# Last feed-forward of a fused four-layer block: batch 0 quantised and transposed within the preceding cross attention, first weights split there, GpSimd subtraction in quarters

### Which function is being tuned?

```python
x = x + _L3_xattn_ref(_layernorm(x), ctx_1024, ctx_1024, 0, mask_SxS2_ff0)   # 32 heads, 512 keys
x = x + _L3_ffn_ref(_layernorm(x), L3_ffn_w_gate, L3_ffn_w_up, L3_ffn_w_down)

def fake_quant(x):                       # 8 bits, one scale per token
    scale = jnp.maximum(jnp.max(jnp.abs(x), axis=-1, keepdims=True) / 127, 1e-8)
    return jnp.clip(jnp.round(x / scale), -128, 127) * scale

def _L3_ffn_ref(hidden_states, w_gate, w_up, w_down):     # 512 -> 1792 -> 512, float32
    xq = fake_quant(hidden_states)
    inter = jax.nn.silu(xq @ w_gate.T) * (xq @ w_up.T)
    return fake_quant(inter) @ w_down.T
```

### What was edited?

Batch 0's tiles are normalised, quantised and transposed during steps 42 to 63 of the cross attention, and the first half of gate/up block 0 is issued before its last product with the values. The first four half splits and the first two subtractions are made there too, in memory that the cross attention doesn't use; every subtraction is now four instructions of a quarter each. Gate/up runs in a new order, `(block, tile)`: the two tiles of batch 0 over blocks 0 and 1, then those of batch 1, then blocks 2 and 3 over all tiles. The parts get eight places in memory (`HOME`), each freed by a stated block (`FREED`), and the splits of the down weights are placed between the blocks; the transposes of the first hidden tile come before the last block.

```diff
+BLOCKS = [(0, 0), (0, 1), (1, 0), (1, 1), (0, 2), (0, 3), (1, 2), (1, 3)]
+BLOCKS += [(blk, t) for blk in (2, 3) for t in range(4)]
+HOME = [0, 1, 2, 3, 4, 5, 0, 1, 2, 3, 6, 7, 0]
+EARLY = [42, 43, 47, 48, 50, 51, 53, 54]
+FREED = {6: BLOCKS.index((0, 3)) + 1, 7: BLOCKS.index((0, 3)) + 1, 8: BLOCKS.index((1, 3)) + 1,
+         9: BLOCKS.index((1, 3)) + 1, 12: len(BLOCKS)}
...
@@ TensorE, cross
+                    if k and j == NJ + 1:
+                        hidden_half(0, 0)
                     if j >= 2:
                         values(j - 2)
...
+                    if k and j == NJ - 3:
+                        pe.wait_ge(*xm_ok(1, 8 * NU))
+                        turn_tile(xn, 0, xq_ok, 0, 0)
+                        turn_tile(xn, 1, xq_ok, 0, 0)
                     keys(j)
...
@@ TensorE, feed3
+            def hidden_half(i, m):
+                blk, t = BLOCKS[i]
+                if m == 0:
+                    pe.wait_ge(*xnT_ok(7, t + 1))
+                    if i >= 2:
+                        pe.wait_ge(*in_ok(0, i - 1))
+                hi_lo = parts(2 * blk + m)
...
-                turn_hidden(0)
+                for i in range(len(BLOCKS)):
+                    if i:
+                        hidden_half(i, 0)
+                    hidden_half(i, 1)
+                    if i == 2:
+                        turn_tile(xn, 2, xq_ok, 0, 0)
+                        turn_tile(xn, 3, xq_ok, 0, 0)
+                    if i == len(BLOCKS) - 2:
+                        turn_hidden(0)
...
@@ ScalarE, cross and feed3
+                    if k and j in (22, 24, 26, 28):
+                        split((j - 22) // 4, (j - 22) // 2 % 2)
+                    if k and j in (NJ - 1, NJ):
+                        quantised(j - NJ + 1)
...
+                after = {0: 4, 3: 5, 6: 6, 7: 7, 8: 8, 9: 9, 10: 10, 11: 11}
+                split(2)
+                split(3)
+                for i, (blk, t) in enumerate(BLOCKS):
...
@@ VectorE, cross
+                def early(j):
+                    t = j % 2
+                    if j < 2:
+                        dve.wait_ge(*xo_ok(1, NU // 4))
+                        step(dve.bn_stats(stats[:, t, :], x[:, t, :]))
+                        dve.bn_aggr(mv[:, t, :], stats[:, t, :]).then_inc(mv_ok.sem, 1)
+                    elif j < 4:
+                        dve.wait_ge(*rstd_ok(7, t + 1))
+                        dve.tensor_scalar(xn[:, t, :], x[:, t, :], mv[:, t, 0:1], rstd[:, t:t + 1],
+                                          ALU.subtract, ALU.mult).then_inc(xn_ok.sem, 1)
+                    elif j < 6:
+                        dve.wait_ge(*xn_ok(7, t + 1))
+                        scaled(0, t, xn[:, t, :])
+                    else:
+                        rounded(0, t, xn[:, t, :], xq_ok)
...
+                    if k and j in EARLY:
+                        early(EARLY.index(j))
...
@@ GpSimd, cross and feed3
+                    if k and 8 <= u < 12:
+                        rest((u - 8) // 2, 2 * (u % 2), 2 * (u % 2) + 2)
+                    if k and u == 11:
+                        root(7, 0)
+                        root(7, 1)
...
+            def rest(i, a, b):
+                n = ITEMS[i][2] // 4
+                if a == 0:
+                    pool.wait_ge(*wc_ok(0, i + 1))
+                for q in range(a, b):
+                    at = slice(q * n, (q + 1) * n)
+                    ins = pool.tensor_tensor(v("wlo%d" % HOME[i])[:, at], v("wraw%d" % (i % WS))[:, at],
+                                             v("whi%d" % HOME[i])[:, at].bitcast(F32), ALU.subtract)
+                if b == 4:
+                    ins.then_inc(wl_ok.sem, 1)
...
             def feed3():
-                norm(7)
...
+                root(7, 2)
+                root(7, 3)
+                for i in range(2, len(ITEMS)):
+                    rest(i, 0, 4)
```

More of the change, by code:

```diff
@@ L185, in sbuf_map @@
                ("mh", [P, QT, 4], F32R)) <= at["ctx"]
[L187 to L190, removed]
+    end = lay(low, ("inter", [P, NT, I3], F32))
+    assert lay(end, ("sil0", [P, W3], F32), ("sil1", [P, W3], F32)) <= at["rden"]
+    end = lay(at["rden"] + QT * 2 * XR * 4, ("xqT", [P, DC, T], F32R))
+    end = lay(end, ("iqT", [P, F3, T], F32R))
+    assert lay(at["iqT"], *[("w%s%d" % (n, i), [P, DC * W3], F32R) for i in (4, 5) for n in ("hi", "lo")]) <= end
+    end = lay(end, *[("w%s%d" % (n, i), [P, DC * W3], F32R) for i in (2, 3) for n in ("hi", "lo")])
+    assert end >= high + half
+    assert lay(end, *[("w%s%d" % (n, i), [P, DC * W3], F32R) for i in (0, 1) for n in ("hi", "lo")]) <= nc.sbuf_usable_end
+    assert lay(at["xn"], ("whi6", [P, 3 * D], F32R)) <= at["xnT"]
+    assert lay(at["xnT"], ("wlo6", [P, 3 * D], F32R)) <= at["ctx"]
+    assert lay(at["mask_q"], ("whi7", [P, 3 * D], F32R), ("wlo7", [P, 3 * D], F32R)) <= at["x"]
     assert lay(mix, ("wraw0", [P, DC * W3], F32), ("wraw1", [P, DC * W3], F32)) <= low
@@ L1009, in mixture, with parts @@
                     experts(t)
-            def feed3():
[L1012 to L1032, removed]
+            def parts(i):
+                pe.wait_ge(*wl_ok(0, i + 1))
+                return [v("whi%d" % HOME[i]), v("wlo%d" % HOME[i])]
+            def hidden_half(i, m):
[5 more added lines that the diff above has]
+                hi_lo = parts(2 * blk + m)
+                for c in range(DC):
+                    for p, w in enumerate(hi_lo):
+                        mm = pe.matmul(ps[:, 2 * m + i % 2, 0:W3], v("xqT")[:, c, t * P:(t + 1) * P],
+                                       w[:, c * W3:(c + 1) * W3], start=(c == 0 and p == 0),
+                                       stop=(c == DC - 1 and p == 1))
+                if m:
+                    mm.then_inc(gu_ok.sem, 1)
+            def feed3():
+                iqT = v("iqT")
                 def turn_hidden(t):
@@ new lines, in split, with quantised @@
+            def split(i, half=None):
+                n = ITEMS[i][2]
+                part = slice(0, n) if half is None else slice(half * n // 2, (half + 1) * n // 2)
+                act.wait_ge(*w_in[i % WS](i // WS, 16))
+                if i in FREED:
+                    act.wait_ge(*gu_ok(0, FREED[i]))
+                ins = act_copy(v("whi%d" % HOME[i])[:, part], v("wraw%d" % (i % WS))[:, part])
+                if half != 0:
+                    ins.then_inc(wc_ok.sem, 1)
+            def quantised(t):
+                act.wait_ge(*tr_ok(7, t + 1))
+                act_copy(v("xqT")[:, :, t * P:(t + 1) * P],
+                         ps[:, 4 + t, :].rearrange("p (c q) -> p c q", c=DC), bias=-MAGIC).then_inc(xnT_ok.sem, 1)
@@ L1406, in feed3, with turned_hidden @@
+            def feed3():
+                def turned_hidden(t):
                     for q in range(4):
@@ L1411, in feed3 @@
                             .then_inc(iT_ok.sem, 1)
+                after = {0: 4, 3: 5, 6: 6, 7: 7, 8: 8, 9: 9, 10: 10, 11: 11}
+                split(2)
+                split(3)
+                for i, (blk, t) in enumerate(BLOCKS):
+                    if i == len(BLOCKS) - 1:
+                        turned_hidden(0)
+                    act.wait_ge(*gu_ok(0, i + 1))
+                    if i >= 2:
+                        act.wait_ge(*in_ok(0, i - 1))
+                    act.activation(v("sil%d" % (i % 2))[:, :], ps[:, i % 2, 0:W3], ACT.Silu,
+                                   scale=v("sc3")[:, 0, t:t + 1]).then_inc(si_ok.sem, 1)
+                    if i == 2:
+                        quantised(2)
+                        quantised(3)
+                    if i in after:
+                        split(after[i])
                 split(12)
+                for t in range(1, NT):
+                    turned_hidden(t)
             rat(0)
@@ L1869, in mixture @@
                     read_weights(1, 0, 3)
-            def feed3():
[L1872 to L1884, removed]
-                norm(7)
-                for t in range(NT):
-                    dve.wait_ge(*xn_ok(7, t + 1))
[L1889 to L1901, removed]
@@ new lines, in _, with scaled, rounded @@
+            sc, inv, tops = v("sc3"), v("isc3"), v("route")[:, 0, :, :]
+            def scaled(m, t, src):
+                step(dve.tensor_reduce(sc[:, m, t:t + 1], tops[:, t, 0:NB3] if m else src, AX.X, ALU.max,
+                                       apply_absolute_value=True))
+                step(dve.tensor_scalar(sc[:, m, t:t + 1], sc[:, m, t:t + 1], 1.0 / QMAX, QEPS, ALU.mult, ALU.max))
+                step(dve.reciprocal(inv[:, m, t:t + 1], sc[:, m, t:t + 1]))
+            def rounded(m, t, src, done):
+                step(dve.tensor_scalar(src, src, inv[:, m, t:t + 1], MAGIC, ALU.mult, ALU.add))
+                dve.tensor_scalar(src, src, MAGIC + QMAX, MAGIC - QMAX - 1, ALU.min, ALU.max).then_inc(done.sem, 1)
@@ new lines, in feed3, with block @@
+            def feed3():
+                inter = v("inter")
+                def block(i):
```

(37 more changed lines are left out.)

### What does the profiler show before the change?

One profiled execution on the slowest core, in us unless ns is written; L12 is line 12 of the kernel. 1 busy time (PEld: TensorE's weight loads), 2 busy tenths in 40 slices (PEclk: granted clock), 3 DMA queues, 4 the chain that ended last, 5 costly groups with the idle time before them and its releaser, 6 DMA issues.

```text
span 883.7 us, 13480 instructions
## 1 busy us (share of the span) xinstructions
PE 729.7 (83%) x5154; PEld 459.9 (52%) x5154; DVE 525.7 (59%) x1246; ACT 426.6 (48%) x596; POOL 230.5 (26%) x351
## 2 busy tenths in 40 slices
PE   4899594579998999997978977457899999379788
PEld 3664372368673444444576445243344444159777
DVE  5565837665366866663577165774676666454671
ACT  3684635346422766664133663511376666434331
POOL 6023303332520101003420521251011001425731
PEclk9855578599996999998987557878799999769989
DMA  9900000400003000000020000000400000024201
GB/s 222 389 6 2 0 1 0 111 1 1 0 1 123 2 2 2 2 1 2 0 85 1 1 0 1 0 1 3 165 2 1 2 1 2 2 82 155 95 1 48
DMA packets 19304, 33.51 MB, mean 38 GB/s; under 512 B 3124, under 2 KB 12744, under 8 KB 18984
## 3 DMA queue, kind: packets, MB, share of 16 engines
q1 hardware_dynamic: 19240, 32.65, 11.7%
HBM read 31.60 MB, written 1.05 MB: 37 GB/s over the span
## 4 chain that ended last, share of the span: by engine, by line
PE 69%; DVE 18%; ACT 5%; POOL 3%; issue 3%; DMA 1%; SPq 0%; DVEq 0%; POOLq 0%; ACTq 0%
PE ps L882 8%; PE ps L870 8%; PE ps L907 6%; PE ps L1029 6%; PE ps L780 4%; PE ps L859 4%; PE ps L893 4%; PE ps L984 3%; PE ps L1051 3%; PE ps L821 2%; PE ps L700 2%; PE ps L613 2%; PE ps L718 2%; DVE u L1615 1%; DVE w L1629 1%
## 5 line engine op out<-in xcount | busy, mean ns | idle before, releaser
L1772 DVE CUSTOM_DVE_ANT_0 junk<-ps,mask_q 128x512 bf16<-128x512 f32 x256 | 166.8, 688 | 75.6 <-PE ps L870 74.6
L1339 ACT ACTIVATE px<-ps 128x1024 f32<-128x1024 f32 x128 | 131.0, 1024 | 50.2 <-PE ps L893 46.4
L485 PE MATMUL ps<-identr,xn 128*128 128x128 f32 x128 | 31.5, 395 | 89.4 <-DVE xn L1441 48.3
L870 PE MATMUL ps<-kx,qt 50*128 50x512 f32 x256 | 80.7, 528 | 5.3 <-DVE qst L1772 4.4
L882 PE MATMUL ps<-mask,ident 128*32 128x512 bf16 x1024 | 80.6, 392 | 0.0
L907 PE MATMUL ps<-px,vx 128*32 128x256 f32 x1024 | 78.0, 381 | 1.1 <-ACT px L1339 1.1
L485 PEld LDWEIGHTS ps<-identr,xn 128*128 128x128 f32 x128 | 21.3, 200 | 99.2 <-DVE xn L1441 53.1
L2058 POOL CAST mh<-qst 128x8 fp32r<-128x8 f32 x32 | 6.9, 216 | 227.0 <-DVE qst L1772 227.0
L2109 POOL TENSOR_TENSOR wlo<-wraw,whi 128x1792 fp32r<-128x1792 f32 (+2 forms) x13 | 50.4, 3900 | 58.3 <-ACT whi L1091 58.3
L893 PE MATMUL ps<-qm,kx 50*128 50x512 f32 x256 | 60.3, 412 | 0.0
L870 PEld LDWEIGHTS ps<-kx,qt 50*128 50x128 f32 x256 | 32.8, 194 | 47.9 <-DVE qst L1772 24.9
(11 more groups left out here) (297 smaller groups left out, 1592.0 us busy)
## 6 DMA issues: line engine op xcount, KB each, us to landing
wraw<-in_wg SPq DMA_DIRECT2D x4, 896.0 KB, 4.8
wraw<-in_wu SPq DMA_DIRECT2D x4, 896.0 KB, 5.8
mw<-in_mw SPq DMA_DIRECT2D x2, 1552.0 KB, 6.4
wraw<-in_wd SPq DMA_DIRECT2D x4, 768.0 KB, 4.5
gq<-in_gq SPq DMA_DIRECT2D x4, 688.0 KB, 15.2
uq<-in_uq SPq DMA_DIRECT2D x4, 688.0 KB, 18.4
dq<-in_dq SPq DMA_DIRECT2D x3, 768.0 KB, 21.7
mst<-in_maskT SPq DMA_DIRECT2D x4, 512.0 KB, 10.9
```

Of the source, the lines that this page charges most:

```text
L485: mm = pe.transpose(ps[:, 4 + t, c * P:(c + 1) * P], src[:, t, c * P:(c + 1) * P], ident)
L870: pe.matmul(ps[:, 4 + h, :], v("qt%d" % (u % 2))[rows(h), p * S + qt * P:p * S + (qt + 1) * P], kx[rows(h), gp, b * S2:(b + 1) * S2], star ...
L1339: act.activation(v("px%d" % (j % 4))[:, :, :], ps[:, bank:bank + 2, :], ACT.Exp)\
L1772: dve.tensor_tensor_reduce(v("junk")[:, h, :], ps[:, 4 + h, :], v("mask_q")[:, qt, :], 1.0, -3.0e38, ALU.add, ALU.max, qst[:, b * QT + qt, ...
```

### How fast was the old version?

| | |
|---|---|
| median of 3 runs | 876.39 us (874.1 to 881.02) |
| profiled execution, its own time | 885.45 us |
| its span | 883.7 us |
| TensorE matmuls busy | 729.7 us (83%) |
| VectorE busy | 525.7 us (59%) |
| ScalarE busy | 426.6 us (48%) |
| GpSimd busy | 230.5 us (26%) |
| chain of waits, shares | TensorE 69%, VectorE 18%, ScalarE 5%, GpSimd 3% |

### Did it help?

The edit saved 2.7% of the run time.

The changed kernel takes 857.63 us (median of 4 runs, 851.98 to 858.02) against 876.68 us of the kernel before (4 runs): 19.05 us less. The ratio on record for these runs is 0.973, 95% interval 0.9694 to 0.9766; it is not the quotient of the two medians, which is 0.978 and lies just outside. The profiled execution took 851.98 us, its span 850.3 us.

What follows compares the result with a forecast made beforehand. TensorE was taken to set the end, its worst loss the 24 us gap before gate/up. A gain of 27 us less 4 to 5 us charged to the cross attention gave 22 us net: 854 us, range 846 to 863.

Steps and rivals of the forecast that it cites:

- The gap and its remainder: Between the cross attention's last transposes and gate/up: 24 us before; two blocks ready at about 758, the third ending at 777.
- The end: From the third gate/up block to the down projection: thirteen blocks reach 821, down entered near 824 instead of 850.8.
- the locked quantisation of the hidden tiles: Before the down projection: hidden-tile quantisation held up by GpSimd subtractions, claimed off the path by about 824; no separate size.
- the late down weights: Before the down projection: waiting for its weights, claimed off the path by about 824; no separate size.
- The charge for the cross attention: Inserted VectorE, ScalarE and GpSimd work (some 7, 5 and 8 us) mostly fits idle time there; cost 4 to 5 us.
- The sum: Whole kernel: 27 us gained up to the down projection, less 4 to 5 us in the cross attention; net 22 us.
- The rival: Cross attention chain lengthened 20 us, hidden tiles' last four blocks some 14 us; about 883 us; no chance of its own.

### Why was the prediction right?

The forecast was 854 us with 846 to 863; it came to 857.63. The largest part of the gain, 9.3 of the 21.3 us that the traces show, has one cause: two chains behind the cross attention, VectorE's quantisation of the token tiles and GpSimd's subtractions for the weights' low parts, ended at nearly the same time, and the change moved half of both into the cross attention, where they cost 2.6 us. Measured from a fixed instruction in the last cross attention to the end, the kernel went from 225.4 to 204.0 us. With batch 0's quantisation put back behind the cross attention the stretch was 213.2 us, with the first weights' splits put back 212.9, with both put back 213.3. So 9.3 of the 21.3 us need both parts at once, and neither part is worth anything without the other.

- **The gap and its remainder: right in time, half right in what held it.** The forecast said that two blocks would fill the start and that the third would wait for two GpSimd subtractions, those of its own weights, to end 16.8 us behind the last output transposes (777 against 760.2). It ended 17.5 us behind them. But TensorE's long wait, 5.52 us ahead of the block's first half, was ended by VectorE, whose multiply of the first block's result comes behind the quantisation of a tile; GpSimd's last quarter cost 0.49 us more, ahead of the second half. The forecast had VectorE's work merely "beside them"; that the time came out is in part luck, since the two engines ended within 1 us of each other.
- **The end: right in direction, one step wrong.** The forecast put the first down product 63.8 us behind the last output transposes; it came at 67.3. The step that failed is "the locked quantisation of the hidden tiles ... gone from the path". The first hidden tile's multiply still ran beside subtractions, took 5.62 us instead of 1.15, and TensorE stood 3.05 us for it ahead of the last block. With whole subtractions in place of the quarters this multiply took 3.10 us, so the quarters don't cure it here: in both it ended 0.95 us behind GpSimd's run of subtractions. The other half of that sentence, the late down weights, held: with the old order of the end the stretch was 6.05 us longer, because GpSimd then finished the down weights late (TensorE waited 2.75 us for the last of them).
- **The charge for the cross attention: too large.** 4 to 5 us were charged. From that instruction, the cast of the maxima of unit 4 of 16, to the same of unit 15 the trace shows 90.87 us against 90.49, 0.4 us. With only the weights inserted it was 90.46, so that 9 us of GpSimd quarters (eight, of 1.14 us in the mean) and 3.8 us of ScalarE half splits (four of 0.95) cost nothing there, and the 0.4 us are the batch's. From unit 15's cast to the end of the last output transposes it is 13.6 us against 11.4; into this went 1.0 us of transposes and 1.8 us of products that the feed-forward no longer has to do.
- **The sum.** The two misses have opposite signs: 23.2 us between the last output transposes and the down projection, where the forecast had 27, and 2.6 us of cost in the cross attention, where it had 4 to 5. With 0.7 us won behind the first down product that gives 21.3 us; the medians differ by 19.05, the interval of the ratio on record is 20.5 to 26.8 us of 876.68. The forecast's net gain was 22.
- **What the forecast left out: how the terms hang together.** It gave the early work the whole gain. With nothing early, 12.0 us remained in the traces. The quarters alone on the kernel before gave 1.5 us, a ratio of 0.9979 (0.9946 to 1.0012); taken out of the changed kernel they cost 2.55 us, and the new end costs 6.05. These three parts, each measured by undoing it, make 17.9 of 21.3 us. What is left, 3.4 us, was not isolated; the new block order, which lets products start when two tiles are turned and not four, is what else the change does at this place. In the kernel before, the transposes of the second and the fourth tile began at 778.50 and 782.43, so an estimate of what it can bring to the first product is 3.9 us; no run tried it alone. And such parts needn't add up, as the pair shows.

The rival (883 us) had two halves. That every inserted piece lands on the cross attention's chain, 20 us, fell with the 2.6 us that it cost. That the hidden tiles' quantisation still meets subtractions, some 14 us, was true of the first tile, at 3.05 us of TensorE's time.

The change used quarters against the blocking of VectorE. The Trainium skill, page "SBUF — State Buffer", section "SBUF: two separate sides", says that VectorE and GpSimd share a pair of ports as an exclusive lock, held for the whole instruction; VectorE takes it for an instruction in a two-port mode or with two SBUF inputs. The 512-wide steps agree with such a lock, though no trace shows their mode: 4.17 us beside a whole subtraction, 1.2 us (1212 and 1234 ns) beside quarters, 0.48 and 0.43 us with none. The 5.62 us of the 1792-wide step beside quarters don't follow from it, as the last section shows.

### What carries over to other kernels?

When a stage's first product needs two things from two engines, read the chain of waits for the engine that ends last, and then look when the other one ends: if they are close, moving either one forward can buy nothing, as here, where only both together did. Work for engines with slack can go into a stage set by another engine at a small price: some 20 us of it cost 2.6 us here. That its pieces must be short against the slack, with nothing in the chain waiting behind them, is likely but was not varied. Cutting an instruction into quarters to shorten a blocking made the cutting engine slower here (4.5 to 4.7 against 4.06 us), so it pays little where that engine is next in the chain, as on the kernel before (1.5 us). And the last row of the chain ahead of a wait needn't be what most of the wait was for: look at the idle time before each of the waiting engine's own rows.

### What did the runs show of the hardware?

In the changed kernel back-to-back quarters didn't let a wide VectorE step in, and in another they did. VectorE and GpSimd rows of the changed kernel's timeline, 799 to 826 us:

```profile
798.67 10.76 POOL L2183 TENSOR_TENSOR wlo<-wraw,whi 128x384 fp32r<-128x384 f32 x11
...
804.76 5.62 DVE L1935 TENSOR_SCALAR inter<-inter,isc 128x1792 f32<-128x1792 f32 x1
...
813.37 1.15 DVE L1935 TENSOR_SCALAR inter<-inter,isc 128x1792 f32<-128x1792 f32 x1
```

The first step begins while the eleven quarters run, and ends at 810.38, 0.95 us after the last of them (809.43); at least four instruction boundaries of GpSimd went by. Narrow steps (512 wide) got through within one quarter. The three kernels with early work put back, and the one with whole subtractions, show the same: the step took 5.62, 5.67, 5.25 and 3.10 us, and ended 0.95 or 0.96 us behind GpSimd's run each time. But width alone isn't the reason. With the old order of the end, the same step on the four hidden tiles took 1.37 to 1.89 us beside sixteen such quarters (VectorE and GpSimd rows of that timeline):

```profile
810.22 22.29 POOL L2182 TENSOR_TENSOR wlo<-wraw,whi 128x384 fp32r<-128x384 f32 x16 [10.29 <-ACT whi L1117]
810.81 1.37 DVE L1934 TENSOR_SCALAR inter<-inter,isc 128x1792 f32<-128x1792 f32 x1
...
815.88 1.89 DVE L1934 TENSOR_SCALAR inter<-inter,isc 128x1792 f32<-128x1792 f32 x1
```

There the first step began 0.59 us behind the start of GpSimd's run, in the changed kernel 19.8 us behind it. The kernel before with quarters alone did as the old end (1.36 to 1.90 us). What decides between the two was not tried.

TensorE paid for a wait twice. In the changed kernel it stood 5.5 us ahead of the third block; the windows around it (stretch, length, busy of TensorE, its weight loads, VectorE, ScalarE and GpSimd, then the granted clock, DMA share and GB/s):

```profile
755.60:764.90 9.30, 3.33 (x9) 2.48 (x8) 8.96 (x13) 1.67 (x2) 9.30 (x9) 0.67 0.33 99
764.90:769.60 4.70, 4.67 (x17) 4.21 (x18) 2.02 (x4) 1.05 (x2) 4.55 (x4) 0.56 0.63 195
769.60:802.00 32.40, 32.40 (x162) 30.02 (x161) 12.51 (x20) 16.67 (x18) 21.57 (x21) 1.00 0.38 114
```

Behind the wait the granted clock was 0.56 over 4.7 us (0.67 over the stretch with the wait in it), mostly the lower of the two levels, 1.2 GHz, and eight products took 3.35 us; at 1.00 eight take 1.62 (32.45 us for 160).

The part of the kernel that the change doesn't touch varies from one execution to the next: unit 4's cast stood at 658.34 us in the kernel before and at 646.28 to 656.33 in the other seven traces. A difference of a few microseconds between two spans says nothing until it is placed in a stretch.
